# An eight-core graph-attention and expert kernel: early dot products, centred weights, a one-step LayerNorm gain, another load order and more idle products

## The diff under test

- The dot products of groups 2 and 3 (parts 3 and 4) are made in the opening stage and go to a corner of a Z1 bank; one ScalarE copy (`dots`) brings them to SBUF, and `weigh` reads them there.
- A new VectorE stage `ends` centres W (as read back), W3 and b3 along the output features, so that z has zero mean over the features. `gain` is then one product of z and the LayerNorm weight for a whole part, which waits for z and no longer for the statistics.
- The split of the router weights is done in one operation less.
- The first part of the packed weights loads without the batch-norm columns, x of group 0 is loaded ahead of its transposed copy, and the batch-norm stages come later.
- All four engines get a new order of stages, with idle products in other places: 46 instead of 35 in all.

```diff
--- before.py
+++ after.py
...
-for _name, _width in (("wt", P), ("w1", P), ("a", 1), ("bn", 5 * 2 * NE), ("w2", P), ("w3", P), ("lng", P), ("lnb", P),
-                      ("b1", 1), ("b2", 1), ("wr", NE), ("br", NE), ("bo", P), ("b3", P)):
+for _name, _width in (("wt", P), ("w1", P), ("a", 1), ("bn", 5 * 2 * NE), ("w2", P), ("lng", P), ("lnb", P), ("b1", 1),
+                      ("b2", 1), ("wr", NE), ("br", NE), ("bo", P), ("w3", P), ("b3", P)):
     PACK[_name] = slice(_at, _at + _width)
     _at += _width
 PACK_WIDTH = _at
-PACK_FIRST = PACK["bn"].stop
+PACK_FIRST = PACK["a"].stop
...
+        ends = packed[:, PACK["w3"].start:PACK_WIDTH + P].rearrange("p (k d) -> p k d", d=P)
...
+        DOTS_PSUM = Z1[:, 1, 8:8 + GB * 2]
...
             if kind == "z":
                 engine.wait_ge(s.gained, i + 1)
+                engine.wait_ge(s.stat_b_done, i + 1)
...
             sp.dma_start(packed[:, 0:PACK_FIRST], pack[:, 0:PACK_FIRST]).then_inc(s.w_landed, 16)
+            sp.dma_start(tok_in[0][:, 0:GB * P], tok[0][:, 0:GB * P]).then_inc(s.x0_landed, 16)
             sp.dma_start(xt[0][:, :], xt_in[0]).then_inc(s.xt0_landed, 16)
-            sp.dma_start(tok_in[0][:, 0:GB * P], tok[0][:, 0:GB * P]).then_inc(s.x0_landed, 16)
             sp.dma_start(tok_in[0][:, GB * P:], tok[0][:, GB * P:]).then_inc(s.tok0_landed, 16)
-            sp.dma_start(packed[:, PACK_FIRST:], pack[:, PACK_FIRST:]).then_inc(s.pack_landed, 16)
+            sp.dma_start(packed[:, PACK_FIRST:PACK_WIDTH], pack[:, PACK_FIRST:]).then_inc(s.pack_landed, 16)
             sp.dma_start(xt[1][:, :], xt_in[1]).then_inc(s.xt1_landed, 16)
...
-                    wait_free(pe, f"a{i}")
+                    if g < 2:
+                        wait_free(pe, f"a{i}")
                     if chunks.start == 0:
                         pe.wait_ge(xt_landed[g], 16)
                     for b in range(chunks.start, chunks.stop):
-                        mm = pe.matmul(bank("a", i)[:, b * P:b * P + 1], xt[g][:, columns(b)], wa_col[:, :], start=True, stop=True)
+                        to = bank("a", i)[:, b * P:b * P + 1] if g < 2 else DOTS_PSUM[:, (g - 2) * GB + b:(g - 2) * GB + b + 1]
+                        mm = pe.matmul(to, xt[g][:, columns(b)], wa_col[:, :], start=True, stop=True)
                     mm.then_inc(s.fdot_done, 1)
...
+                    if g >= 2:
+                        wait_free(pe, f"a{i}")
                     pe.wait_ge(s.probs_ready, i + 1)
...
-                        mm = pe.matmul(bank("z", i)[:, columns(b)], mlp2[g % 2][:, columns(b)], w3, start=False,
+                        mm = pe.matmul(bank("z", i)[:, columns(b)], mlp2[g % 2][:, columns(b)], w3_c, start=False,
                                        stop=(b == chunks.stop - 1))
...
+                if name == "dots":
+                    act.wait_ge(s.fdot_done, len(PARTS))
+                    act.activation(late_dots[:, :], DOTS_PSUM, ACT.Copy).then_inc(s.dots_ready, 1)
...
+                if name == "ends":
+
+                    dve.wait_ge(s.pack_landed, 16)
+                    dve.wait_ge(s.w_ready, 1)
+                    dve.tensor_reduce(end_sum[:, :], ends, AX, ALU.add).then_inc(s.end_sum, 1)
+                    dve.wait_ge(s.end_sum, 1)
+                    dve.tensor_scalar(end_mean[:, :], end_sum[:, :], 1.0 / P, None, ALU.mult).then_inc(s.end_mean, 1)
+                    dve.wait_ge(s.end_mean, 1)
+                    dve.tensor_tensor(ends_c[:, :, :], ends, end_mean[:, :].unsqueeze(2).broadcast_to([P, 3, P]), ALU.subtract
+                                      ).then_inc(s.ends_centred, 1)
...
+                    if g < 2:
+                        dve.wait_ge(s.fdot_done, i + 1)
+                        dots = by_chunk(bank("a", i))[:, chunks, 0]
+                    else:
+                        dve.wait_ge(s.dots_ready, 1)
+                        dots = late_dots[:, (g - 2) * GB:(g - 1) * GB]
...
-                    dve.wait_ge(s.aggr_b_done, i + 1)
-                    for b in range(chunks.start, chunks.stop):
-                        done = dve.scalar_tensor_tensor(gained[g % 2][:, b, :], bank("z", i)[:, columns(b)],
-                                                        mean_var["b"][g][:, b, 0:1], lng, ALU.subtract, ALU.mult)
-                    done.then_inc(s.gained, 1)
+                    dve.wait_ge(s.z_done, i + 1)
+                    dve.tensor_tensor(gained[g % 2][:, chunks, :], by_chunk(bank("z", i))[:, chunks, :],
+                                      lng.unsqueeze(1).broadcast_to([P, n, P]), ALU.mult).then_inc(s.gained, 1)
...
-                    dve.tensor_scalar(rw[g][:, 0:NE], ex[g][:, :], ex_sum[g][:, 0:1], None, ALU.mult).then_inc(s.rw_ready, 1)
-                    dve.tensor_scalar(rw_split[g][0:C, :], ex[g][0:C, :], ex_sum[g][0:C, 0:1], None, ALU.mult
-                                      ).then_inc(s.rw_top_ready, 1)
+                    dve.tensor_scalar(rw[g][0:C, 0:NE], ex[g][0:C, :], ex_sum[g][0:C, 0:1], None, ALU.mult).then_inc(s.rw_ready, 1)
                     dve.wait_ge(s.rw_hi_ready, g + 1)
+                    dve.scalar_tensor_tensor(rw[g][C:P, 0:NE], ex[g][C:P, :], ex_sum[g][C:P, 0:1], rw_hi[g][C:P, :], ALU.mult,
+                                             ALU.subtract).then_inc(s.rw_split_ready, 1)
                     dve.wait_ge(s.rw_ready, g + 1)
-                    dve.tensor_tensor(rw_split[g][C:P, :], rw[g][C:P, 0:NE], rw_hi[g][C:P, :], ALU.subtract
-                                      ).then_inc(s.rw_split_ready, 1)
-                    dve.wait_ge(s.rw_top_ready, g + 1)
                     dve.wait_ge(s.rw_split_ready, g + 1)
...
 PE_ORDER = order("""
-    warm.7 wprep warm.2 fdot.0 fdot.1 warm.6 fdot.2 warm.6 turn.0 warm.4 turn.1 warm.2 mix.0 mix.1 mlp1.0 mlp1.1
-    mlp2.0 zmix.0 mlp2.1 zmlp.0 zmix.1 turn.2 zmlp.1 e1_turn.0 mix.2 warm.2 mlp1.2 mlp2.2 e1_turn.1 zmix.2 warm.2
-    x_turn.0 warm.2 x_turn.1 zmlp.2 warm.2 L1.0 L1.1 router.0 L1.2 L1.3 L2.0 rw_turn.0 L2.1 y_bias.0 route.0 L1.4
-    L1.5 L2.2 x1_turn.0 L2.3 L3.0 fdot.3 L1.6 L2.4 x_turn.2 L1.7 L2.5 L3.1 L3.2 L1.8 L1.9 L2.6 router.1 turn.3 L3.3
...
+    warm.7 wprep warm.2 fdot.0 warm.2 fdot.1 warm.10 turn.0 warm.6 turn.1 fdot.2 warm.1 mix.0 mix.1 mlp1.0 warm.2
+    fdot.3 mlp1.1 zmix.0 mlp2.0 mlp2.1 zmlp.0 fdot.4 warm.2 zmix.1 zmlp.1 warm.4 turn.2 warm.4 mix.2 e1_turn.0
+    e1_turn.1 warm.2 zmix.2 mlp1.2 x_turn.0 mlp2.2 x_turn.1 warm.4 zmlp.2 L1.0 router.0 L1.1 L1.2 L2.0 L2.1 L1.3
+    route.0 rw_turn.0 L1.4 y_bias.0 L2.2 L3.0 L1.5 x1_turn.0 L2.3 L3.1 L1.6 L1.7 turn.3 x_turn.2 L2.4 L2.5 mix.3
+    L1.8 L2.6 L3.2 router.1 mlp1.3 L2.7 L3.3 zmix.3 route.1 mlp2.3 L3.4 rw_turn.1 L2.8 zmlp.3 y_bias.1 L3.5 L3.6
...
-    wa_copy w_copy exp.0 exp.1 e1_abs.0 e1_abs.1 mix.0 mix.1 bn_abs leaky1.0 exp.2 leaky1.1 leaky2.0 eo_hi.0
-    leaky2.1 e1_fold.0 e1_fold.1 mix.2 e1_hi.0 leaky1.2 e1_hi.1 xt.0 leaky2.2 xt.1 e2_hi.0 h1.0 e2_hi.1 h1.1 h1.2
-    ex.0 h1.3 rw_t.0 h2_relu.0 h2_relu.1 route.0 eo_hi.1 h1.4 y_bias.0 h2_hi.0 h1.5 h2_relu.2 x1t.0 h2_relu.3
...
+    wa_copy exp.0 exp.1 w_copy mix.0 mix.1 e1_abs.0 e1_abs.1 leaky1.0 bn_abs leaky1.1 leaky2.0 leaky2.1 exp.2 dots
+    e1_fold.0 e1_fold.1 eo_hi.0 mix.2 e1_hi.0 eo_hi.1 leaky1.2 e1_hi.1 xt.0 e2_hi.0 xt.1 leaky2.2 h1.0 e2_hi.1 h1.1
+    ex.0 h2_relu.0 h1.2 h1.3 rw_t.0 route.0 h2_relu.1 h2_hi.0 exp.3 h2_hi.1 y_bias.0 h1.4 h2_relu.2 h1.5 h2_relu.3
...
-    steady bn mask w_centre stats_a.0 stats_a.1 bn2 weigh.0 weigh.1 probs.0 probs.1 stats_a.2 pt.0 pt.1 b3 weigh.2
-    e1_sum offset probs.2 stats_z.0 pt.2 stats_z.1 gain.0 gain.1 x1.0 x1.1 stats_c.0 stats_c.1 stats_a.3 x1n.0 x1n.1
-    e1_lo.0 e1_lo.1 x_lo.0 x_lo.1 stats_z.2 feat.0 feat.1 h1_lo.0 h1_lo.1 gain.2 logit.0 h1_lo.2 rw.0 x1.2 h1_lo.3
...
+    steady mask w_centre stats_a.0 stats_a.1 weigh.0 weigh.1 probs.0 bn probs.1 ends pt.0 pt.1 stats_a.2 bn2 b3
+    e1_sum weigh.2 offset stats_z.0 gain.0 probs.2 gain.1 stats_z.1 pt.2 x1.0 x1.1 stats_c.0 stats_c.1 e1_lo.0 x1n.0
+    stats_a.3 x1n.1 e1_lo.1 x_lo.0 feat.0 feat.1 x_lo.1 stats_z.2 logit.0 h1_lo.0 h1_lo.1 rw.0 weigh.3 h1_lo.2
...
-    consts bn_rstd rstd_a.0 rstd_a.1 rstd_a.2 rw_zero xb.0 rstd_b.0 rstd_b.1 rstd_c.0 rstd_c.1 rstd_a.3 e2_scale.0
-    e2_scale.1 e2_lo.0 rstd_b.2 xb.1 e2_lo.1 eo_lo.0 eo_lo.1 h2_lo.0 rstd_c.2 h2_lo.1 h2_lo.2 h2_lo.3 xb.2
...
+    consts rstd_a.0 rstd_a.1 bn_rstd xb.0 rstd_a.2 xb.1 rstd_b.0 e2_scale.0 rstd_b.1 rstd_c.0 rstd_c.1 e2_scale.1
+    rw_zero e2_lo.0 e2_lo.1 rstd_a.3 rstd_b.2 eo_lo.0 eo_lo.1 h2_lo.0 h2_lo.1 rstd_c.2 h2_lo.2 h2_lo.3 residual.0
...
```

More of the change, by code:

```diff
@@ L113, in __init__ @@
         self.mlp2_ready = new("mlp2_ready")
+        self.end_sum = new("end_sum")
+        self.end_mean = new("end_mean")
+        self.ends_centred = new("ends_centred")
+        self.dots_ready = new("dots_ready")
         self.b3_hi_ready = new("b3_hi_ready")
@@ L203, in build @@
         mask = sb("mask", [P, C])
-        packed = sb("packed", [P, PACK_WIDTH])
```

(62 more changed lines are left out.)

29 lines of the change are left out of this document (6 added, 23 removed).

## The computation

```python
# x: (8, 2048, 128); adj: (8, 2048, 2048); attention only inside blocks of k = 64 positions
h = layernorm(x)
Wh = h @ W                                   # 128 x 128
e = leaky(Wh_blocks @ a, 0.2)                # one dot product for each token
scores = softmax(adj_blocks * e[..., None])  # 64 x 64 blocks
out = scores @ Wh_blocks
y = leaky(leaky(out @ W1 + b1, 0.01) @ W2 + b2, 0.01) @ W3 + b3
z = y + out
x = x + ((z - mean(z)) / sqrt(var(z) + 1e-5) * ln_g + ln_b)
# then 8 experts on layernorm(x), weighted by a softmax over mean(x, batch) @ Wr + br
h1 = relu(bn(u @ E1 + b1)); h2 = relu(bn(h1 @ E2 + b2)); y = h2 @ Eo + bo
x = x + sum_e y_e * w_e
```

## Baseline

| | us |
|---|---|
| median of 3 executions | 129.75 (129.46 to 130.0) |
| the profiled execution's own time | 129.23 |
| its span on core 0, the slowest | 127.5 |
| PE / PEld busy | 117.1 / 78.8 |
| VectorE (DVE) busy | 102.0 |
| ScalarE (ACT) busy | 93.3 |
| GpSimd (POOL) busy | 75.4 |

### One profiled run, no edit

The page is one execution under the profiler, slowest core; times in us unless marked ns, Lnnn a source line. Parts: engine busy times, 40 slices in busy tenths (PEclk is TensorE's granted clock), DMA queues, the critical chain, the costliest instruction groups (busy, mean ns, idle before and its releaser), DMA issues. The chain is left out here.

```text
span 127.5 us, 2072 instructions; the slowest of 8 cores (125.0 to 127.5 us)
## 1 busy us (share of the span) xinstructions
PE 117.1 (92%) x561; PEld 78.8 (62%) x563; DVE 102.0 (80%) x328; ACT 93.3 (73%) x219; POOL 75.4 (59%) x77
## 2 busy tenths in 40 slices
PE   5899998969867899999999999999999999999990
PEld 1477465827533486577577777676676666667850
DVE  1388369899899999989999997899996989667602
ACT  4014739961555999978985899986899997999920
POOL 3760610227976285297997904477287295489980
PEclk9999999999999999999999999999999999999999
DMA  3899960000000000000000200000002000002002
GB/s 109 199 320 308 331 231 2 8 0 0 0 0 0 0 0 3 0 5 0 0 3 0 82 5 0 3 3 0 0 0 82 5 0 0 0 0 82 0 0 82
DMA packets 2602, 5.93 MB, mean 47 GB/s; under 512 B 288, under 2 KB 544, under 8 KB 2592
## 3 DMA queue, kind: packets, MB, share of 16 engines
q1 hardware_dynamic: 2592, 5.82, 14.3%
HBM read 4.77 MB, written 1.05 MB: 46 GB/s over the span
## 5 line engine op out<-in xcount | busy, mean ns | idle before, releaser
L934 POOL TENSOR_TENSOR h_lo<-h,h_hi 128x512 fp32r<-128x512 f32 x32 | 41.4, 1311 | 22.7 <-ACT h_hi L646 22.7
L870 DVE TENSOR_TENSOR h<-Z,route 128x512 f32<-128x512 f32 x32 | 21.7, 686 | 4.4 <-ACT Z L640 4.0
L640 ACT ACTIVATE Z<-Z,t_col,s_col 128x512 f32<-128x512 f32 x32 | 23.5, 757 | 1.1 <-PE Z L511 0.9
L861 DVE SCALAR_TENSOR_TENSOR h_lo<-Z,h_hi 128x512 fp32r<-128x512 f32 x32 | 21.4, 683 | 2.3 <-ACT h_hi L634 2.3
L646 ACT ACTIVATE h_hi<-h 128x512 fp32r<-128x512 f32 x32 | 19.8, 636 | 2.3 <-DVE h L870 2.1
L634 ACT ACTIVATE h_hi<-Z 128x512 fp32r<-128x512 f32 x32 | 18.5, 599 | 3.2 <-PE Z L498 3.2
L508 PE MATMUL Z<-h_hi,e_hi 128*128 128x512 f32 x32 | 15.5, 484 | 0.2 <-POOL e_lo L938 0.2
L394 PE MATMUL Y<-steady 128*128 128x512 bf16 x33 | 13.5, 548 | 1.6 <-DVE steady L666 1.5
L519 PE MATMUL Y<-h_hi,eo_hi 128*128 128x512 f32 x32 | 14.1, 440 | 0.0
L522 PE MATMUL Y<-h_lo,eo_hi 128*128 128x512 f32 x32 | 12.8, 400 | 0.2 <-POOL h_lo L934 0.2
L494 PE MATMUL Z<-x_hi,e_hi 128*128 128x512 f16 x32 | 12.3, 383 | 0.5 <-DVE h_lo L861 0.5
(11 more groups left out here) (163 smaller groups left out, 249.5 us busy)
## 6 DMA issues: line engine op xcount, KB each, us to landing
tok_in<-in_tok_dram SPq DMA_DIRECT2D x3, 384.0 KB, 10.1
xt<-in_xt_dram SPq DMA_DIRECT2D x4, 256.0 KB, 7.9
out_dram<-out_sb SPq DMA_DIRECT2D x4, 256.0 KB, 2.0
e1t<-in_e1t_dram SPq DMA_DIRECT2D x1, 512.0 KB, 8.8
e<-in_e_dram SPq DMA_DIRECT2D x1, 512.0 KB, 10.0
eo<-in_eo_dram SPq DMA_DIRECT2D x1, 512.0 KB, 11.1
packed<-in_pack_dram SPq DMA_DIRECT2D x1, 393.0 KB, 5.8
tok_in<-in_tok_dram SPq DMA_DIRECT2D x1, 256.0 KB, 4.8
```

The lines of the kernel that those rows point to most:

```text
L640: act.activation(Z2[:, i % 2, :], Z2[:, i % 2, :], ACT.Relu, bias=t_col[:, 1, e:e + 1], scale=s_col[:, 1, e:e + 1]).then_inc(s.h2_relu_rea ...
L861: dve.scalar_tensor_tensor(h1_lo[d][:, :], Z1[:, i % 2, :], 0.0, h1_hi[d][:, :].bitcast(F32), ALU.max, ALU.subtract).then_inc(s.h1_lo_read ...
L870: dve.tensor_tensor(by_batch(h2[i % Q_DEPTH]), Z2[:, i % 2, :].rearrange("p (b q) -> p b q", q=C), route[g % 2][:, e, :].unsqueeze(1).broa ...
L934: pool.tensor_tensor(h2_lo[i % DEPTH][:, :], h2[i % Q_DEPTH][:, :], h2_hi[i % DEPTH][:, :].bitcast(F32), ALU.subtract).then_inc(s.h2_lo_re ...
```

## A guess before measuring

It took the opening to wait for TensorE and the expert stage to be bound by VectorE's and ScalarE's fixed sums. Gains of 0.8 us in the opening and 1 us from VectorE made 1.8 us: 127.9 us, range 125.6 to 130.4.

## Timing with the edit

Change in run time: +1.1%.

The changed kernel takes 131.6 us (median of 4, 130.06 to 131.87) against 129.84 us before: ratio 1.0108, 95% interval 1.0061 to 1.0156. It is slower, by a little over 1%, where 127.9 us had been forecast. (The quotient of the two medians alone is 1.014.) Three of the four executions took 131.57 to 131.87 us and had a core that spanned 129.8 to 130.1 us; in the fourth, 130.06 us, no core spanned more than 128.2 us. In 27 more executions of the kernel before, the slowest core spanned 127.5 to 128.5 us, 128.2 in the middle.

The account below looks back on a forecast made before the run.

Parts of the forecast that it names:

- The dots of part 2 and the idle products held up the turns: Opening, TensorE: without those dots ahead, turn 0 comes near 13 us instead of 15.2, turn 1 near 14.5.
- The moved work gives most of the 2 us back: Before the first expert product: group 1's statistics and dots and both feature sums return most of 2 us, leaving 0.8 us.
- VectorE and ScalarE are nearly full, so each works off a fixed sum: Expert stage, 80 to 100 us: VectorE is busy 17.9 and ScalarE 17.6 of 20 us, so fixed sums set the end.
- VectorE has 2.3 us less, worth 1 us: After the opening: gain saves VectorE 1.5 us and router split 0.8 us; 1 us of this reaches the time.
- The prediction's own rival: Opening: sixteen idle products stay at 0.42 us, turn 1 from 16.5 us, expert stage 1.5 us later, 130.8 us; slower 0.15.

## Review

### Why the prediction was wrong

**Main cause.** The change is slower by 1.1% because of how it arranges the work (stage orders, loads, early dot products, idle products), not because of its new operations. With the new operations alone (centring, one-step gain, shorter router split) in the old arrangement the kernel took 129.99 us, ratio 1.0008 with an interval of 0.9996 to 1.0021. On the slowest core of the two profiled executions 2.5 us are lost between the mix of part 0 and the first expert product (17.0 to 19.5 us), 0.8 us in the first expert group (17.9 to 18.7 us) and 0.2 us behind it (75.2 to 75.4 us); 0.8 us was won ahead of the mix (17.4 to 16.6 us). The other seven cores lose 2.0 to 3.2 us in the first of these stretches and the same 0.8 us and up to 0.2 us in the others. The sum, 2.6 us, is too high by 0.7, since the profiled core of the kernel before spans 127.5 us and its slowest core usually 128.2; the two medians differ by 1.8 us.

**"The dots of part 2 and the idle products held up the turns": right, and it paid on the wrong cores.** Turn 0 was to come near 13 us and turn 1 near 14.5 us. They came at 13.8 and 15.3 us on the slowest core, because the ten idle products still ran at 0.42 us, the 1.2 GHz pace (4.39 us in all). On a core whose pace doubled early the same ten took 2.3 us and turn 0 came at 9.9 us:

```profile
7.54 2.32 PE L406 MATMUL Y<-steady 128*128 128x512 bf16 x10
9.87 0.44 PE L413 MATMUL F<-ident,probs 128*128 128x128 f32 x2
```

The metric is the slowest core. Seven cores had their mix of part 0 at 12.3 to 12.8 us, that one at 16.6 us. Before, it was 14.2 to 17.4 us: the seven early cores then waited 0.9 to 2.0 us for the transposed input of group 1, whose dot products now stand behind the turns. The gain went mostly to cores that don't set the time. In the one execution of the change in which no core spanned more than 128.2 us, the time was 130.06 us; that no core was late there is inferred from the spans, as only one execution has a trace.

**"The moved work gives most of the 2 us back", a net 0.8 us left: mis-sized, the step that failed first.** Behind the mix 2.5 us are lost on the slowest core, where 1.2 us (2 less 0.8) had been allowed, and this is more than was won there. VectorE's timeline tells the ingredients on that core: 0.9 us of the statistics of group 1 and 0.5 us of batch-norm columns now run behind the mix, 1.1 us of feature sums ahead of the first expert product, and 0.75 us is a hold on x1n; the shorter gain takes off 0.35 us. But they don't add up to the stretch, as VectorE doesn't set it alone: with the new operations in the old arrangement it was busy 0.4 us less in this stretch (15.0 us instead of 15.4), which stayed at 17.0 us. With the statistics and the feature sums put back in VectorE's order, VectorE was ready 1.2 us ahead of the first expert product and the stretch still took 19.6 us: that product stands behind the last MLP product of group 1 on TensorE, which waits for ScalarE's `mlp`, and starts when it is through (34.46 us there; 36.04 us with the change). With the hold taken away the stretch fell by 0.35 us, to 19.1 us. With the front of group 1 put forward it grew to 21.7 us, since the MLP of part 1 came late instead. The old opening order with the early dots, late batch norm and new loads in it took 18.2 us. So about 1.2 us of the 2.5 go with those pieces, and about 1.3 us with the new order. That the front of group 1 ends last is seen; which of its waits would have to go stays open, as no run of the changed kernel brought the stretch back to 17.0 us.

**"VectorE and ScalarE are nearly full, so each works off a fixed sum": the wrong engine.** Between 80 and 100 us VectorE was busy 17.94 and ScalarE 17.60 of 20 us, but TensorE, in the same row, 20.00 of 20. From the ninth expert product to 110 us TensorE is busy 57.68 of 57.70 us. A busy TensorE is modelled, and its products may come faster than its busy time says, but it waited for 0.2 us in all there. VectorE idles 15 us of the last 75. So less work on VectorE could give little there, whatever its sum.

**"VectorE has 2.3 us less, worth 1 us": wrong in both numbers.** With the new operations alone VectorE's busy time from the first expert product on fell by 0.5 us (77.7 to 77.2 us). Part of the gain was in the opening, and the operation that left the router split had overlapped its neighbours: the three operations between `rw_hi` and `spread` took 0.65 us, and the two that are left take 0.59 us. The time from there to the end was 93.2 us against 93.1 before: 0.2 to 0.4 us won behind the first expert group, and 0.35 us lost in it, where TensorE waits 1.02 us for the router weights instead of 0.66.

**What the prediction had no term for: operations that take longer in another order.** Moving stages changes what runs beside what. In the first expert group four operations of x1 take 2.40 us instead of 1.13, beside GpSimd's subtractions. With GpSimd made to wait for them, and nothing else changed, they took 1.38 us and the group 18.2 us instead of 18.7, on all eight cores: 0.5 of the 0.8 us is shown to be this. Behind that group TensorE waits 1.25 us for one `spread` operation, held to 1.64 us from 0.69 beside two GpSimd subtractions; no run took that hold away. Over the whole trace the VectorE operations that last over 0.25 us beyond the median of their kind add up to 4.3 us on the slowest core, against 0.9 us before (held time that overlaps a neighbour is counted in it, so this is an upper bound). That is enough to explain why VectorE's busy time rose from 102.0 to 103.5 us with less to do. The Trainium skill, "SBUF — State Buffer", section "Who interferes with whom", says that a VectorE instruction with two SBUF inputs contends with a GpSimd instruction that reads SBUF, and that the ports which the two share are an exclusive lock. x1 reads `gained` and `xb` from SBUF, and the trace agrees: its held operation lasts 1.36 us, beside an h_lo subtraction of 1.43 us, and ends 0.15 us after it.

**The prediction's own rival came nearest, by another path.** The strongest way to the other side was a slow pace for all sixteen idle products, turn 1 no earlier than 16.5 us, VectorE work moved behind it and an expert stage 1.5 us later, 130.8 us in all; slower got a chance of 0.15. Measured: the expert stage 1.6 us later on the slowest core (36.0 against 34.4 us) and 131.6 us. That the 1.5 us fits is in part luck. Turn 1 was earlier than it feared, at 15.3 us, only the first ten of the sixteen idle products were slow (the other six took 1.46 us in all), and what was won at the turns was lost between the mix and the first expert product. It lacked the first expert group, 0.8 us more.

**Would fewer idle products have helped?** Not as tried. Without the sixteen at the turns the kernel took 132.63 us (1.0125, 1.0044 to 1.0205). The mix came by 13.9 us on every core, but TensorE stood idle for 2.5 us ahead of turn 0, its two products took 0.69 us where 0.44 us stand behind idle products, and the granted clock was 0.50 on the slowest core from 8.3 to 22.0 us; the way from the mix to the first expert product took 22.7 us there. The Trainium skill, "TensorE: Matmul & The Clock Gate", section "What's actually happening", says that the throttled state is the default and activity releases it. This run agrees, with those numbers.

### What to carry to other kernels

Read a gain on the core that sets the time: what is cut ahead of a wait that only the early cores had helps only them. An engine 90% busy in a stretch need not be bound by its sum: read the whole row, and look for the one that is full (here TensorE, 20.00 of 20 us, beside VectorE's 17.94). Take the trace apart at two or three marks that both kernels have, and ask this for each stretch. Compare the profiled execution's span with those of the other executions before its stretches are added up. When stages move on engines with a fixed order, budget what each operation will run beside: on VectorE, operations whose inputs are all in SBUF beside GpSimd work can take as long as one GpSimd operation. And half of an order may be worth less than either whole: the new opening with the old rest took 133.7 us and the old opening with the new rest 134.6 us, against 129.8 and 131.6 us.
